# A graph kernel in software-pipelined turns: the second norm and gravity's scaling moved to ScalarE, and the length rows made by one transpose and four shuffles

**Profile.** The page is one execution under the profiler, slowest core; times in us unless marked ns, Lnnn a source line. Parts: engine busy times, 40 slices in busy tenths (PEclk is TensorE's granted clock), DMA queues, the critical chain, the costliest instruction groups (busy, mean ns, idle before and its releaser), DMA issues.

```text
span 166.8 us, 2884 instructions; the slowest of 8 cores (165.5 to 166.8 us)
## 1 busy us (share of the span) xinstructions
PE 161.2 (97%) x1081; PEld 145.3 (87%) x1081; DVE 142.5 (85%) x371; ACT 85.4 (51%) x149; POOL 22.3 (13%) x40
## 2 busy tenths in 40 slices
PE   6999899999999999999999999999999999999993
PEld 6987688899988988999889889998899899997862
DVE  1869999789999999999999899969999997338983
ACT  4368927896987513362971435455125345441410
POOL 1300627141040013003000040000001300002000
PEclk9999999999999999999999999999999999999999
DMA  5897530540000030000003000000030000000015
GB/s 147 218 310 250 157 118 2 170 144 6 0 0 0 4 126 0 0 4 2 0 0 130 0 0 0 4 0 0 0 126 6 0 0 4 0 0 0 0 63 189
DMA packets 3324, 9.08 MB, mean 54 GB/s; under 512 B 496, under 2 KB 752, under 8 KB 3312
## 3 DMA queue, kind: packets, MB, share of 16 engines
q1 hardware_dynamic: 3168, 8.91, 16.7%
q10 hardware_dynamic: 144, 0.00, 0.0%
HBM read 6.82 MB, written 2.10 MB: 53 GB/s over the span
## 4 chain that ended last, share of the span: by engine, by line
PE 77%; DVE 9%; DMA 8%; ACT 2%; SPq 2%; issue 1%
PE bank L263 14%; PE bank L264 14%; PE bank L265 14%; DMA x<-in_w_fold 8%; PE bank L1119 7%; PE bank L1278 5%; PE bank L1287 4%; PE bank L1279 4%; PE bank L1245 4%; PE bank L1244 4%; PE bank L1146 1%; PE bank L1148 1%; DVE y_gram L845 1%; PE bank L1137 1%; DVE lang_grav L849 1%
## 5 line engine op out<-in xcount | busy, mean ns | idle before, releaser
L263 PE MATMUL bank<-ht_hi,w_lo 128*128 128x256 f32 x120 | 33.9, 283 | 0.0
L264 PE MATMUL bank<-ht_lo,w_hi 128*128 128x256 f32 x120 | 33.3, 277 | 0.0
L265 PE MATMUL bank<-ht_hi,w_hi 128*128 128x256 f32 x120 | 33.3, 277 | 0.0
L263 PEld LDWEIGHTS bank<-ht_hi,w_lo 128*128 128x128 f32 x120 | 22.6, 189 | 0.1
L264 PEld LDWEIGHTS bank<-ht_lo,w_hi 128*128 128x128 f32 x120 | 22.6, 188 | 0.1
L265 PEld LDWEIGHTS bank<-ht_hi,w_hi 128*128 128x128 f32 x120 | 22.5, 188 | 0.0
L545 ACT ACTIVATE z_hi<-bank 128x512 fp32r<-128x512 f32 x16 | 9.4, 587 | 12.1 <-PE bank L265 12.1
L1245 PE MATMUL bank<-z_half,z_hi 128*128 128x256 f32 x64 | 14.7, 276 | 0.0
L1244 PE MATMUL bank<-z_lo,z_hi 128*128 128x256 f32 x64 | 14.7, 276 | 0.0
L405 POOL TENSOR_TENSOR rstd<-var,minus_half 128x2 f32<-128x2 f32 x7 | 5.8, 823 | 62.0 <-DVE var L1052 61.8
L258 DVE TENSOR_TENSOR z_lo<-bank,z_hi 128x512 fp32r<-128x512 f32 x16 | 10.9, 684 | 3.2 <-ACT z_hi L545 3.1
(11 more groups left out here) (201 smaller groups left out, 412.0 us busy)
## 6 DMA issues: line engine op xcount, KB each, us to landing
xs<-in_x SPq DMA_DIRECT2D x3, 512.0 KB, 5.8
y_gram<-in_w_fold SPq DMA_DIRECT2D x2, 512.0 KB, 8.8
y_gram<-in_w_lang_t SPq DMA_DIRECT2D x2, 512.0 KB, 5.7
out_x<-x SPq DMA_DIRECT2D x2, 512.0 KB, 2.6
out_x<-x SPq DMA_DIRECT2D x3, 256.0 KB, 2.1
xs<-in_x SPq DMA_DIRECT2D x2, 256.0 KB, 3.2
lang_grav<-in_w_fold SPq DMA_DIRECT2D x1, 512.0 KB, 10.4
x<-in_w_fold SPq DMA_DIRECT2D x1, 512.0 KB, 12.6
```

The costliest lines, as they stand in the source:

```text
L263: nc.tensor.matmul(dst, lhs_lo, rhs_hi, start=(begins and n == 0), stop=False)
L264: nc.tensor.matmul(dst, lhs_hi, rhs_lo, start=False, stop=False)
L265: last = nc.tensor.matmul(dst, lhs_hi, rhs_hi, start=False, stop=(ends and n == len(pairs) - 1))
```

**Old kernel.**

- time, median of 3 runs: 168.68 us (lowest 168.44)
- the profiled execution's time: 168.75 us
- its span, slowest core (all cores): 166.8 us (165.5 to 166.8)
- TensorE matmul busy: 161.2 us, 97%
- VectorE busy: 142.5 us, 85%
- ScalarE busy: 85.4 us, 51%
- GpSimd busy: 22.3 us, 13%
- share of TensorE in the chain that ended last: 77%
- share of VectorE in it: 9%

**Task.**

```python
h = jnp.maximum(_layernorm(x), 0.0)
x = x + gnn0(h, wq, wk, adj, bm)     # att = softmax(leaky(q + k)); relu(adj @ (h att) + bm)
h = jnp.maximum(_layernorm(x), 0.0)  # the second norm
# gnn1, with weights W_lang, W_grav, W_V, W_O
z_l = h @ W_lang.T;  z_g = h @ W_grav.T;  v = h @ W_V.T
zn  = z_l / max(norm(z_l), EPS)
A_l = max(zn @ zn.T, 0) * not_eye                                # "lang"
sq  = sum(z_g * z_g, -1)
A_g = exp(-max(sq + sq.T - 2 z_g @ z_g.T, 0) / (2 sigma**2)) * not_eye   # "grav"
K_l = A_l * adj / max(sum(A_l * adj), EPS)                       # the same for K_g
K   = w_l * K_l + (1 - w_l) * K_g
x   = x + (K @ v) @ W_O.T
```

**Patch.** In turns 0 to 3 `shift2` holds -mean x rstd of both row tiles, and in turns 1 to 3 ScalarE makes both tiles of the second norm (with the relu, which the next step makes again), where VectorE did; in turns 1 and 2 it stands between the two copies of the mixed nodes. In turns 1 to 3 GpSimd writes `cols` out to 128 columns, TensorE transposes that once in place of four transposes, and VectorE spreads the result by four shuffles from PSUM to SBUF. In turns 2 and 3 ScalarE scales gravity's part by its inverse degree, where VectorE did.

```diff
--- before.py
+++ after.py
@@ -98,6 +98,8 @@
         r_rows = sb("r_rows", [P, D])
         wide_r = sb("wide_r", [P, P])
         wide_cols = sb("wide_cols", [P, P])
+        wide_len = sb("wide_len", [P, P])
+        len_rows = sb("len_rows", [P, D])
         wide = wide_cols[:, :].rearrange("p (g n) -> p g n", n=DT)
         att = sb("att", [P, DT, D])
         normed2 = att[:, 0:CT, :]
@@ -114,7 +116,7 @@
         mv2 = sb("mv2", [P, CT, 2])
         var2 = sb("var2", [P, CT])
         rstd2 = sb("rstd2", [P, CT])
-        shift2 = sb("shift2", [P, 1])
+        shift2 = sb("shift2", [P, CT])
         ht_hi = sb("ht_hi", [P, 2, DT, C], F32R)
         ht_lo = sb("ht_lo", [P, 2, DT, C], F32R)
         gap("before_z_hi", 320)
@@ -233,7 +235,9 @@
         sq_made = sems("sq_made", 2)
         len_clamped = sem("len_clamped")
         cols_made = sem("cols_made")
+        wide_len_made = sem("wide_len_made")
         rows_ready = sem("rows_ready")
+        len_rows_made = sem("len_rows_made")
         relu_made = sem("relu_made")
         dist_made = sem("dist_made")
         lang_made = sem("lang_made")
@@ -469,6 +473,12 @@
                     pool.wait_ge(len_clamped, b_count)
                     nc.gpsimd.tensor_tensor(cols[:, 0:2], cols[:, 0:2], minus_half[:, 0:2],
                                             ALU.pow).then_inc(cols_made, 1)
+                    if t != LAST_B:
+                        pool.wait_ge(cols_made, b_count)
+                        pool.wait_ge(sq_made[1], b_count)
+                        nc.gpsimd.tensor_copy(wide_len[:, :].rearrange("p (g n) -> p g n", n=DT),
+                                              cols[:].unsqueeze(1).to_broadcast([P, P // DT, DT])).then_inc(
+                            wide_len_made, 1)
 
         @block.scalar
         def _(act):
@@ -612,6 +622,11 @@
                 if t > 1 and has_a:
                     features_high(0)
                     features_high(1)
+                    act.wait_ge(deg_mixed, k_count)
+                    for ct in range(CT):
+                        last = nc.scalar.activation(grav[:, ct, :], grav[:, ct, :], ACT.Copy,
+                                                    scale=deg[:, 2 + ct:3 + ct])
+                    last.then_inc(grav_scaled, 1)
                 if has_a and t > 0:
                     exponentials()
 
@@ -650,6 +665,14 @@
                     nc.scalar.activation(sigma, sigma, ACT.Exp).then_inc(mix_made, 1)
                     weight_high(0, 0)
                     weight_high(0, 1)
+                def second_norm(row_tiles):
+
+                    act.wait_ge(shift2_made, a_count)
+                    for ct in row_tiles:
+                        last = nc.scalar.activation(normed2[:, ct, :], x2[:, a % 2, ct, :], ACT.Relu,
+                                                    scale=rstd2[:, ct:ct + 1], bias=shift2[:, ct:ct + 1])
+                    last.then_inc(normed_made, 1)
+
                 def inverse_rows():
 
                     act.wait_ge(inv_rows_ready, a_count)
@@ -682,9 +705,7 @@
                     first_norm(n)
                     act.wait_ge(x2_made[0], 1)
                     fold_move((1,))
-                    act.wait_ge(shift2_made, 1)
-                    nc.scalar.activation(normed2[:, 1, :], x2[:, 0, 1, :], ACT.Relu, scale=rstd2[:, 1:2],
-                                         bias=shift2[:, 0:1]).then_inc(normed_made, 1)
+                    second_norm((1,))
                 if t >= LAST_A and has_b:
                     copy_y(0)
                 if has_b:
@@ -694,10 +715,14 @@
                         mixed_copy(k, ct)
                     grav_exp()
                     mixed_copy(b, 0)
+                if t == LAST_A:
+                    second_norm(range(CT))
                 if has_b and t != LAST_B:
                     for ct in range(CT):
                         if ct not in mixed_late(b):
                             mixed_copy(b, ct)
+                        if t < LAST_A and ct == 0:
+                            second_norm(range(CT))
                 if has_a and t > 0:
                     nodes_high(a)
                 if has_b and t != LAST_B:
@@ -878,7 +903,7 @@
                     fold_low(1, (0,))
                 if t == 1:
                     features_low(feature_halves(a)[0])
-                if has_k:
+                if has_k and not has_a:
 
                     dve.wait_ge(deg_mixed, k_count)
                     for ct in range(CT):
@@ -1055,14 +1080,11 @@
                     if has_b:
                         gram_sum(0)
                     dve.wait_ge(rstd2_made, a_count)
+                    nc.vector.scalar_tensor_tensor(out=shift2[:], in0=mv2[:, :, 0], scalar=-1.0, in1=rstd2[:],
+                                                   op0=ALU.mult, op1=ALU.mult).then_inc(shift2_made, 1)
                     if t == 0:
-                        nc.vector.scalar_tensor_tensor(out=shift2[:], in0=mv2[:, 1, 0:1], scalar=-1.0, in1=rstd2[:, 1:2],
-                                                       op0=ALU.mult, op1=ALU.mult).then_inc(shift2_made, 1)
-                    for ct in range(1 if t == 0 else CT):
-                        last = nc.vector.tensor_scalar(normed2[:, ct, :], x2[:, a % 2, ct, :], mv2[:, ct, 0:1],
-                                                       rstd2[:, ct:ct + 1], ALU.subtract, ALU.mult)
-                    last.then_inc(normed_made, 1)
-                    if t == 0:
+                        nc.vector.tensor_scalar(normed2[:, 0, :], x2[:, 0, 0, :], mv2[:, 0, 0:1], rstd2[:, 0:1],
+                                                ALU.subtract, ALU.mult).then_inc(normed_made, 1)
                         norm_low(n)
                 if has_b:
                     if not has_a:
@@ -1083,7 +1105,12 @@
                             nodes_low(a, h)
 
                     dve.wait_ge(rows_ready, b_count)
-                    rows = bank[:, rows_bank(b), :].rearrange("p (k c) -> p k c", k=2)
+                    if t == LAST_B:
+                        rows = bank[:, rows_bank(b), :].rearrange("p (k c) -> p k c", k=2)
+                    else:
+                        shuffle_rows(len_rows, bank[:, rows_bank(b), 0:P], len_rows_made)
+                        dve.wait_ge(len_rows_made, b_count)
+                        rows = len_rows[:, :].rearrange("p (k c) -> p k c", k=2)
                     nc.vector.scalar_tensor_tensor(
                         out=grav[:], in0=gram[:, 1], scalar=-2.0, in1=rows[:, 1:2, :].to_broadcast([P, CT, C]),
                         op0=ALU.mult, op1=ALU.add).then_inc(dist_made, 1)
@@ -1527,9 +1554,13 @@
                     turn_nodes(a, (0,))
                 if has_b:
 
-                    pe.wait_ge(cols_made, b_count)
-                    pe.wait_ge(sq_made[1], b_count)
-                    spread(bank[:, rows_bank(b), :], cols, rows_ready)
+                    if t == LAST_B:
+                        pe.wait_ge(cols_made, b_count)
+                        pe.wait_ge(sq_made[1], b_count)
+                        spread(bank[:, rows_bank(b), :], cols, rows_ready)
+                    else:
+                        pe.wait_ge(wide_len_made, b_count)
+                        turned_rows(bank[:, rows_bank(b), 0:P], wide_len, rows_ready)
                     if t == LAST_B:
                         mixed_nodes(b, 0, DT // 2, DT)
                         mixed_nodes(b, CT - 1)
```

**Predicted.** The prediction took TensorE, busy for 97% of the span, to set the time in turns 1 to 3. It summed 168.7 - 1.0 + 0.2 to 0.4 of new waits - 0.2 to about 167.8 us, range 166.9 to 168.9.

**Effect.** Change in run time: +0.75%.

The kernel got slower: 170.04 us (median of 14 runs) against 168.75 us, a ratio of 1.0075 with a 95% interval of 1.0047 to 1.0104. The time was forecast at 167.8 us, inside 166.9 to 168.9.

The account below looks back on a forecast made before the run.

Parts of the forecast that it names:

- VectorE breaks even: VectorE, turns 1 to 3: 0.91 us of norm removed, 0.97 us of shuffles and 0.1 us of shift added; q's part 0.1 to 0.2 us later.
- the 0.4 us of slack: Before q's part is used by TensorE: it ended at 105.66 and was used at 106.07, about 0.4 us.
- the sum's term for new waits: TensorE's added waits, such as for q's part in turns 2 and 3 and the norm: 0.2 to 0.4 us in all.
- Nine transposes saved, 1.0 us: TensorE, turns 1 to 3: three fewer transposes of the lengths a turn, 9 x 0.11 = 1.0 us less.
- all of it lies where TensorE is dense: TensorE, turns 1 to 3: the whole 1.0 us of saved transposes falls where it is busy almost without waits.
- ScalarE has room for the norm: ScalarE: two tiles at about 0.8 us, in time in turn 2; in turns 1 and 3 perhaps 0.1 to 0.2 us each.
- The low part that TensorE had waited for in turn 1: Low part of the mixed nodes that ended last in turn 1 comes earlier, worth some 0.2 us.
- Gravity's scaling: Moved to ScalarE, takes about what it took on VectorE, behind q's part; slack before the transposed kernel absorbs it.
- The way to slower: Norm on ScalarE and added VectorE work make TensorE wait 0.5 us a turn for transposes and q's part: 169.2 us.
- GpSimd's copy fitted: GpSimd's widening copy of the lengths should fit before TensorE's one transpose of them; no size given.

**Why the prediction was wrong.**

The main cause of the slowdown is the place of the four shuffles of the lengths: they stand on VectorE behind its wait for the last mixed nodes, on the way to q's part, for which TensorE then waits. With the lengths' part undone alone the kernel took 168.69 us, with that part alone 170.19 us, against 168.6 to 168.75 us before and 170.04 us with the full change. With only the shuffles taken out of the full change it took 167.65 us. With exactly the same operations, but the shuffles of turn 2 moved ahead of that wait and those of turn 3 somewhat forward, it took 168.76 us; nearly all of that was won in turn 2.

**"VectorE breaks even" is the step that failed.** The prediction set 0.91 us of norm removed against 0.97 us of shuffles and 0.1 us of shift added, and found q's part 0.1 to 0.2 us later, with waits of about 0.1 us. These sizes were right: the shuffles' stretch is 0.97 us long, the shift took 0.07 us. But in turn 2 a wait lies between the two, that of VectorE for the high part of the mixed nodes, which ScalarE makes from TensorE's last product of them. Ahead of it the removed norm made VectorE early, and its idle time there rose from 0.23 to 1.14 us in turn 2. Behind it the shuffles counted in full: the stretch from the wait's end to q's part went from 5.57 to 6.56 us. The sum that should have been made is 0.99 us later, plus 0.33 us that TensorE asks earlier for its three saved transposes, less the 0.4 us of slack that the prediction itself had read: 0.9 us. That is what the head of turn 3 shows: q's part came 1.02 us behind the start of the product ahead of it (105.90 to 106.92), where it was 0.12 us before (105.95 to 106.07). The trace counts 0.74 us of it as TensorE's wait, and 0.66 us at the head of turn 2. So the sum's term for new waits, 0.2 to 0.4 us, was mis-sized: the waits for q's part (1.4 us), for a low part in turn 4 (0.3 us) and for the norm in turn 1 (0.2 us) came to 1.9 us.

The idle 0.23 us before the change was the sign to read: in turn 2 VectorE was already waiting at that point, so nothing removed ahead of it could reach q's part. In turn 1 it had not been waiting, and there about 0.4 us of the saved norm came through (the way from the first Gram sum to q's part grew by 0.58 us, not 0.97). About 0.2 us was lost because VectorE, now early, had to wait for the same high part of the mixed nodes (its second low part started 0.79 us behind the first, before 0.61 us), and about 0.2 us at the low parts of the normed nodes, which started 0.82 us later again where it was 0.59 us before: the norm on ScalarE ends later, and with it the transposes and high parts they are made from.

The Trainium skill, TensorE: Matmul & The Clock Gate, section "Architectural detail: the array is 16× 32×32, not 1× 128×128", says that ScalarE and VectorE work through their queues strictly first in, first out. The trace agrees for VectorE: in turn 2 the lengths' transpose was over at 100.45 us, but the shuffles, queued behind the low parts, ran at 101.95 us. GpSimd's copy of the lengths had been done at 98.57 us, and VectorE idled from 99.00 to 100.14 us; with the transpose put earlier on TensorE and the shuffles earlier on VectorE they ran in that idle time, which then shrank to 0.38 us.

**Nine transposes saved, 1.0 us.** TensorE does have nine fewer, but the gain can only be seen with the shuffles taken away: the lengths' part without them (turns 1 to 3 then read other data of the same size) took 167.97 us, 0.42% less than before, or 0.7 us; the whole change without them 167.65 us, 0.6% or 1.0 us. But the span of the median of the eight cores fell by only 0.1 and 0.3 us from 165.8 us, so the term was right as an upper bound at most. That all of it lies where TensorE is dense did not hold in turn 1: before the change TensorE waited 0.21 us for a low part of the mixed nodes right behind these transposes, and with the lengths' part without shuffles it waited (core 1 of the trace) 0.16 us for GpSimd's copy ahead of the one transpose and still 0.18 us for that low part behind it. Against the gain stand the shuffles, which cost 2.2 to 2.4 us (170.19 less 167.97, 170.04 less 167.65), or 2.0 to 2.3 us by the ratios, each to the kernel before in its own series.

**ScalarE has room for the norm.** This held in the main. In turns 1 and 3 TensorE's transposes of the normed nodes came about 0.3 us later, where 0.1 to 0.2 us was forecast. With norm and gravity alone on ScalarE and the lengths as before, the kernel took the same time as before (ratio 0.9995, interval 0.9962 to 1.0028), so the two moves together are worth nothing that can be measured. The low part that TensorE had waited for in turn 1 did come earlier, as forecast: that wait of 0.2 us is gone. Gravity's scaling took 0.90 us on ScalarE for 0.61 us on VectorE, and VectorE waited 0.2 us for it at the heads of turns 2 and 3.

**The way to slower** was named as a wait of 0.5 us a turn for transposes and q's part, with 169.2 us, above the range that was given. It was the right way for q's part, with too small a size: TensorE waited 0.7 us at the heads of turns 2 and 3, and in turn 3, where no q's part follows, the shuffles delayed the mixed kernel and the low parts behind it instead, another 0.3 us wait in turn 4. GpSimd's copy fitted in the full change; with the lengths' part alone TensorE waited 0.16 us for it in turn 1.

Other addresses of the tiles were ruled out: with only the new tiles allocated the kernel took 168.75 us. Still open is the rest of the reordered kernel's loss against the change without shuffles (168.76 against 167.65 us): in its trace TensorE's one wait of 0.7 us for q's part, behind the shuffles of turn 1 that stayed in place, would be most of it: at the head of turn 2 it stood 0.8 us behind the change without shuffles, of 1.1 us at the kernel of turn 4. A kernel with those shuffles moved too was not tried.

**What to carry to other kernels.**

Work taken from an engine and work given to it cancel only if no wait lies between them. Mark on the engine's timeline the points where it already idles, and those where it would idle if it came earlier: what is removed ahead of such a point turns into idle time, and what is added behind it is paid, less the slack that the next engine has. Before moving work to another engine, try to put it into the idle time that the removal has opened; here the same instructions in that order were 1.3 us faster (170.04 against 168.76 us).

**What the runs showed of the hardware.**

Four shuffles of 128x128 float32 follow one another every 0.21 us though each shows 0.30 us, and with the step to their reader they hold VectorE for 0.97 us, where the three transposes that they save took TensorE 3 x 0.11 us. GpSimd wrote the 4 lengths out to 128 columns in 0.29 us. The Trainium skill, VectorE: DVE Perf Modes, section "The perf-mode tier table", gives about 2,400 ns for a shuffle of 2,048 elements a partition and one mode for all sources; scaled to 128 elements that is an estimate of 0.15 us. The distance of 0.21 us measured here lies above it, and the measurement decides.
